# In each slot of SyncE's list, the maxima's transfer in front of the stacks' transfers

**Profile.** How to read it: one execution, slowest core, us unless ns; L and a number is a source line. 1 busy time by engine, 2 the same in 40 slices (tenths; PEclk the granted TensorE clock), 3 DMA queues, 4 the chain that set the end, 5 groups by cost and what they waited for, 6 DMA issues and landing times.

```text
span 1195.8 us, 42336 instructions
## 1 busy us (share of the span) xinstructions
PE 1080.7 (90%) x16226; PEld 616.5 (52%) x16226; DVE 825.0 (69%) x2195; ACT 851.5 (71%) x1527; POOL 856.6 (72%) x1804
## 2 busy tenths in 40 slices
PE   5779999999998889888998888999998999999987
PEld 4435555555544445554554553444444566666665
DVE  4358888888887878777887662322325888878775
ACT  2347776777766688787887667787875878878765
POOL 2578888888886678677887424676887878888742
PEclk9789999999998999898999679999998999999988
DMA  6766567665664566666766610000315677777761
GB/s 164 182 129 109 103 111 136 107 108 101 110 111 78 77 102 94 100 102 100 106 99 105 97 20 1 1 0 1 57 20 73 113 119 124 124 119 127 117 111 33
DMA packets 165018, 110.40 MB, mean 92 GB/s; under 512 B 42553, under 2 KB 164434, under 8 KB 164818
## 3 DMA queue, kind: packets, MB, share of 16 engines
q1 hardware_dynamic: 161744, 105.97, 52.8%
q10 hardware_dynamic: 3074, 1.72, 0.6%
HBM read 9.71 MB, written 4.19 MB: 12 GB/s over the span
## 4 chain that ended last, share of the span: by engine, by line
PE 54%; ACT 11%; POOL 8%; SPq 7%; DMA 6%; DVE 5%; issue 5%; ACTq 1%; POOLq 0%; DVEq 0%
PE ps_po L535 10%; PE ps_pj L433 7%; SPq L1004 6%; PE ps_st L514 6%; DMA stacks<-mt 6%; PE ps_nat L486 5%; ACT p L812 5%; PE ps_pj L416 5%; PE ps_pj L411 4%; PE ps_st L547 4%; PE ps_po L556 4%; PE ps_nat L471 3%; PE ps_pj L424 3%; DVE negmax L619 2%; ACT nrm L781 2%
## 5 line engine op out<-in xcount | busy, mean ns | idle before, releaser
L619 DVE TENSOR_REDUCE negmax<-ps_nat 128x8 f32<-128x616 f32 (+1 forms) x384 | 360.6, 939 | 62.3 <-PE ps_nat L486 51.9
L812 ACT ACTIVATE p<-ps_st 128x1024 f32<-128x1024 f32 (+1 forms) x256 | 261.3, 1021 | 165.2 <-PE ps_st L514 164.2
L535 PE MATMUL ps_po<-p,vz 77*32 77x128 f32 (+1 forms) x6144 | 262.0, 291 | 4.7 <-DVE mt L627 2.2
L514 PE MATMUL ps_st<-stacks 64*77 64x128 bf16 (+1 forms) x3072 | 161.0, 227 | 39.2 <-DMA stacks<-mt 28.9
L812 ACT ACTIVATE p<-ps_st,key_bias 77x1024 f32<-77x1024 f32 x128 | 142.1, 1110 | 62.0 <-PE ps_st L514 60.9
L535 PEld LDWEIGHTS ps_po<-p,vz 77*32 77x32 f32 (+1 forms) x6144 | 153.4, 113 | 46.3 <-issue 13.5
L896 POOL TENSOR_TENSOR ot<-vv,den 128x128 f32<-128x128 f32 x192 | 87.7, 457 | 122.7 <-ACT den L800 111.6
L486 PEld LDWEIGHTS ps_nat<-stacks 64*128 64x128 bf16 x3072 | 79.7, 98 | 138.8 <-issue 125.4
L486 PE MATMUL ps_nat<-stacks 64*128 64x77 bf16 (+1 forms) x3072 | 136.4, 211 | 10.4 <-DVE negmax L619 7.2
L514 PEld LDWEIGHTS ps_st<-stacks 64*77 64x77 bf16 (+1 forms) x3072 | 109.9, 113 | 53.4 <-issue 26.9
L627 DVE COPY mt<-ps_po 128x128 bf16<-128x128 bf16 x192 | 42.5, 221 | 112.5 <-PE ps_po L500 112.2
(11 more groups left out here) (149 smaller groups left out, 2112.0 us busy)
## 6 DMA issues: line engine op xcount, KB each, us to landing
stacks<-parts SPq DMA_DIRECT2D x512, 128.0 KB, 3.3
stacks<-parts SPq DMA_DIRECT2D x256, 77.0 KB, 2.8
stacks<-mt SPq DMA_DIRECT2D x192, 32.0 KB, 2.8
p<-in_x_dram SPq DMA_DIRECT2D x16, 256.0 KB
out_dram<-part SPq DMA_DIRECT2D x16, 256.0 KB, 2.3
ot<-in_ctx_dram SPq DMA_DIRECT2D x8, 154.0 KB
gated<-in_ctx_dram SPq DMA_DIRECT2D x8, 154.0 KB
stacks<-in_L_xcond_adaLN_W_dram SPq DMA_DIRECT2D x1, 576.0 KB, 4.3
```

Of the source, the lines that this page charges most:

```text
L514: m = t.matmul(c.ps_st[h][0:nk, S * g:S * g + S], kst[half(h), par, at, nk * j:nk * j + nk], qst[half(h), par, at, S * j:S * j + S], start ...
L535: m = t.matmul(c.ps_po[step % 2][32 * g:32 * g + 32, S * p:S * p + S], c.vz[0:nk, i % 2, step % G, g, at:at + 32], c.p[0:nk, hh, S * g:S * ...
L619: v.tensor_reduce(c.negmax[:, step % 2, :].rearrange("p (h q g) -> p h q g", h=2, q=2)[:, :, p, :], c.nat_pair[:].rearrange("p (h n) -> p ...
L812: a.activation(c.p[0:nk, 2 * p:2 * p + 2, :].rearrange("p h n -> p (h n)"), c.st_pair[0:nk, :], ACT.Exp, bias=bias).then_inc(exped, 1)
```

**Timings so far.**

| what | value |
|---|---|
| time, median of 3 runs | 1186.53 us (1183.35 to 1187.0) |
| profiled execution, its own time | 1197.59 us |
| its span, first to last instruction | 1195.8 us |
| mean granted TensorE clock | 0.946 |
| TensorE busy | 1080.7 us (90%) |
| GpSimd, ScalarE, VectorE busy | 856.6, 851.5, 825.0 us |
| transfers of stacks, of maxima | 768, 192 |
| DMA queue of SyncE | 105.97 MB, 52.8% of 16 engines' span |

**Computes.**

```
x  = x + g * (softmax(mask(q k^T / sqrt(8))) v) @ attn_out_W    # self attention, 128 keys, rotary q and k
x  = x + g * (softmax(qc kc^T / sqrt(8)) vc) @ co_W             # cross attention to ctx, 77 keys
x  = x + g * (gelu(xm @ W1 + b1) @ W2 + b2)                     # MLP, 128 -> 512 -> 128
xq = adaLN(x);  xkv = adaLN(ctx)
x  = x + softmax((xq Wq + bq)(xkv Wk + bk)^T / sqrt(8)) v @ Wp + bp   # second cross attention, 77 keys
```

**Modification.** In SyncE's loop over the slots, the two lines that issue the maxima's transfer now stand ahead of the loop that issues the slot's stacks:

```diff
             for slot in slots:
 ...
-                for i, x, t in at_slot.get(slot, []):
-                    bring_stack(i, x, t)
                 if even(unit_at(slot + 3)):
                     bring_max(unit_at(slot + 3) // 2)
+                for i, x, t in at_slot.get(slot, []):
+                    bring_stack(i, x, t)
```

More of the change, by code:

```diff
@@ L1035, in _ @@
                     bring_key_mask((slot - 40) // 4)
+                if even(unit_at(slot + 3)):
+                    bring_max(unit_at(slot + 3) // 2)
                 for i, x, t in at_slot.get(slot, []):
                     bring_stack(i, x, t)
-                if even(unit_at(slot + 3)):
-                    bring_max(unit_at(slot + 3) // 2)
                 for job in plan.dve_jobs.get(slot, []):
```

**Predicted.** TensorE, busy 90% of the span, sets the time, stopped by SyncE's late issues of maxima. 20 us from waits plus 4 us from the clock, off 1186.5 us, gave 1162 us; range 1150 to 1174 us (0.58).

**Effect.** New time over old: 0.9852, so faster.

The changed kernel takes 1171.33 us (median of 4 runs, 1168.66 to 1173.62) against 1185.3 us before (4 runs); the ratio is 0.9852, with a 95% interval of 0.9813 to 0.9892. That is 14 us faster, and outside the 0.3% that counts as no change. 1162 us had been forecast, 24 us less. The profiled execution took 1169.73 us, 27.9 us less than the profiled one before.

A forecast was written before the change was run, and what follows sets the result against it.

The forecast's parts named there:

- the two large terms: In attentions 1 and 2, up to 28.9 us won from TensorE's waits for maxima, less new waits for k7, leaving 20 us.
- the 4 us for the clock: Attention 1: low clock costs 9 us; half, 4 us, taken as given back.
- Where the time went, and what goes first: L514's waits for maxima, 28.9 us in attentions 1 and 2, fall under 6 us; attention 0 keeps its length within 1 us.
- Only j0 and j1: Of the three maxima advanced in each group, only j0's and j1's waits matter; an advance of 1.9 us covers nearly all.
- Rival C: DMA queue: earlier issue only lengthens the maxima's landing, by up to 1.6 of 1.9 us; 1176 us or less gain; chance 0.08.
- k7 is next: At L486, TensorE meets a new wait for k7, the last stack; 80% kept, 3 to 8 us of wait seen.
- its 3 us for the rest of the groups: Taken off the gain, 23 to 20 us, because SyncE's cycle of 17.3 us is the next path to bind.
- the 0.13 us of the prediction: Worked group of attention 2: SyncE's stand before j3 at r = 7, by which k7's issue moves later.
- rival B: SyncE's 19 issues a group bind whatever their order; k7's use takes over the wait; 1180 to 1188 us; chance 0.14.
- SyncE's stands: Its wait before L984 grows from 4.5 us in twelve groups of attention 2, costing only by way of k7.
- Rival D: SyncE's list at r = 7 and 9: standing for j3 and j0 delays ready stacks; slower, 1196 us; chance 0.10.
- Group length: Groups of attention 2 take 16.7 to 16.9 us in place of 17.47.

The follow-up runs named there:

- experiment 5: The changed kernel run once more, unaltered, in a session with three others: 1172.6 us against 1186.74 us for the kernel before.
- experiments 2 and 1: Changed order in attention 2 alone (1183.1 us) and in attention 1 alone (1180.56 us), rest in the old order, each against 1190.25 us for the kernel before.
- Experiment 6: Changed order, but j3 back behind q0 to q2 in attentions 1 and 2: 1174.47 us against 1186.74 us for the kernel before.
- experiments 9 to 12: Changed order with ScalarE issuing j1 (1165.92 us), j0 and j1 (1158.18), all four maxima (1155.5); lastly old order with j0 and j1 by ScalarE (1168.22).
- experiment 7: Changed order with k stacks of attentions 1 and 2 transferred at full width, same issues: 1186.98 us, 14.4 us above the changed kernel.
- experiment 3: Changed order with k7 of attentions 1 and 2 issued from ScalarE's queue: 1182.6 us against 1190.25 us for the kernel before.

**Why the prediction was right, and where its sizes were off.**

The time lies inside the forecast range, but the gain was 14 us and not 24. The misses of the two large terms point the same way (24.0 us taken from the maxima in place of 28.9, 14.0 us lost to k7 in place of 9), and the 4 us for the clock are not shown.

- **Where the time went, and what goes first: right.** The wait of L514 for maxima fell to 6.9 us, a little more than the forecast of under 6, and attention 0 kept its length (345 us before and 344 after, from its first transfer of maxima to attention 1's first). It ends at about 426 us and not at 390 as the section on the time before has it; no wait for maxima lies between. The advance was sized right: over the 16 groups of attention 1, and over those of attention 2, j0 was issued 3.1 and 2.9 us after it was ready before (medians) and 0.9 and 1.3 us in the changed kernel, j1 4.0 and 4.0 us, then 2.2 and 2.6.
- **Only j0 and j1: nearly.** The prediction says that only their waits matter; 2.7 of the 28.9 us were j3's, and they went too.
- **Rival C: out as a whole, but a part of it holds for j1.** The landing of all maxima fell from a median of 2.8 us to 2.3 (2.35 in experiment 5), and that fall lies for the most part in attention 0 and in j3. j1, which had most of the wait, landed later with the new order: 3.0 us (median) in attention 1 and 2.8 in attention 2 of experiment 5, against 2.3 and 2.5 us in the unchanged attentions of experiments 2 and 1. All nine waits that are left before L514 in the changed kernel, 6.9 us, are j1's.
- **k7 is next: right in kind, wrong in size.** The mis-sized step is "It meets a new wait of 0.4 us and keeps 1.64 of 2.04 us, 80%", with its 3 us for the rest of the groups. 6 + 3 = 9 us were meant to be lost to k7, and 3 to 8 us of wait to be seen. There were 13.6 and 14.0 us in two profiles, so that of 24 us taken from the maxima 10 were left. I had worked with one landing (2.7 us) and one issue of k7 (0.60 us) from one group. In the changed kernel the same group had 3.5 us and 1.43 us, but it is one of the worst: over the 32 groups the issue of k7 had a median of 0.60 us and 4 took over 0.9; of the 22 landings that the trace gives the median is 2.8 us, and 9 took over 3.2. Before, 1 issue took over 0.9 and 4 of 22 landings over 3.2. So late landings and issues explain a part of the wait. k7 was also issued later than by the 0.13 us of the prediction: from j3 ready to k7's issue, over 29 groups, 13.1 us (median) passed before, 13.7 in the changed kernel and 13.9 in experiments 5 and 6. The longest wait, 2.1 us in the last group, stands behind a k7 that was issued in 0.60 us and landed in 2.8. How the 14 us divide between the two is not shown. A share of rival B was in the result: 58% of the recovered wait came back, at k7's use.
- **The clock: mis-sized and misread.** I took 9 us as the price of low clock in attention 1 and expected half of it back. The profile pair seems to give more (0.92 to 0.99). But unchanged attention 1 in another profile had 0.97 and 209 us, and in session with the changed kernel the mean clocks were 0.956 and 0.957. By that pair the term is 1 us. It is not tight: over the runs the kernels of experiments 6 and 1 stood 0.004 and 0.005 above those before them, which by the slope that follows would be 4 and 5 us, so that 0 to 5 us stay open and the forecast of 4 us is not shown. The profiled execution before was one with low clock, 0.946; over 46 runs of the kernel before, 1181 to 1202 us, the mean clock went from 0.944 to 0.964 and the time fell by 9.2 us for each 0.01 (correlation -0.90); with the 22 further runs of it beside experiments 9 to 12 it is 9.1 us and -0.88. Such a fit shows that the two go together, not which brings the other. At 0.946 its line gives 1197.4 us, which is the 1197.59 us of that execution. That accounts for its 11 us over the median of the runs, which I had put down to "fewer waits or less low clock" and left.
- **SyncE's stands: right.** Its wait before L984 in twelve groups of attention 2 went from 4.5 to 8.3 us. Experiment 6, which takes away the stand for j3, found no gain by it. Rival D had no place.
- **Group length:** forecast 16.7 to 16.9 us in attention 2, measured 17.08.
- **Issue or transfer:** the Trainium skill, "DMA: Bandwidth & Descriptors", section Issuing engines are not separate DMA queues, says that issuing from several engines saves only the sequencers' time, usually small. Here that time bound first, though bytes count too (experiment 7): four of SyncE's 20 issues a group moved to ScalarE gave some 17 us, clock included. In the same place it says that all queues run on the same 16 DMA engines; experiment 3 agrees, where with k7 from a second queue j1 landed after 3.8 us in attention 1 (median) in place of 3.0.

**What to carry to other kernels.**

When one queue issues a burst of transfers back to back, each wait behind it is worth only what the next transfer in that list leaves: price that one over all groups of the trace, with the spread of its issues and landings, and not from one group. If an in-order list of issues is the bound, reordering it moves the wait, and taking issues out of it removes the wait. And before a gain is read from two profiles, compare their clocks with those of many runs; here 0.01 of mean clock went with 9 us, two thirds of the whole effect.

**What the runs showed of the hardware that was not expected.**

- A DMA issued from ScalarE held up nothing on ScalarE that could be seen: the issue (0.54 us) and the exponential (1.02 us) both started at 944.76 us, and the next instruction at 945.68.
- A transfer issued close to a small one on another queue lengthened the small one's landing, from 3.0 to 3.8 us (medians of j1 in attention 1, experiments 5 and 3).
- Two small issues of 512 bytes a group cost 32.5 us in the kernel, an estimate of 12 of them by lower clock; 408 KB a group in the same number of issues cost 14.4 us.
- By the 46 runs, 0.01 of mean clock goes with 9.2 us of 1190. The Trainium skill, "TensorE: Matmul & The Clock Gate", Terms, gives the price as throttled time times lost share, by which an estimate for 0.01 is 11.9 us. The measured slope is three quarters of that. That TensorE is busy for 90% of the span would bring the estimate to 10.7 us; the rest is open.
